# Moving the ternary weight quantisation and two dense phases to later slots of a hand-made schedule

## The edit

The first two quantisations move from half-steps -13 and -12 to 4 and 8, the third from -3 to 20, and the first one's steps are now also two half-steps apart. The qkv phase of batch 1 moves from 9 to 14, and the tok phases of batches 2 and 3 from 18 and 30 to 22 and 34. The zero fill of the last rows of `mixed_rows` is issued at half-step 13 in place of 7.

```diff
 DENSE = (
-    ("tok", 0, -20), ("qkv", 0, -8), ("tok", 1, -4), ("bias", 0, 1), ("bias", 1, 2), ("wq", 0, -13), ("wq", 1, -12),
-    ("wq", 2, -3), ("qkv", 1, 9), ("tok", 2, 18), ("tok", 3, 30), ("qkv", 2, 38), ("o", 0, 54), ("ffn", 0, 61),
+    ("tok", 0, -20), ("qkv", 0, -8), ("tok", 1, -4), ("bias", 0, 1), ("bias", 1, 2), ("wq", 0, 4), ("wq", 1, 8),
+    ("wq", 2, 20), ("qkv", 1, 14), ("tok", 2, 22), ("tok", 3, 34), ("qkv", 2, 38), ("o", 0, 54), ("ffn", 0, 61),
...
 def stretched(phase, i, c):
 
-    return 2 * c if phase == 'wq' and i or phase == 'qkv' and 2 <= i else c
+    return 2 * c if phase == 'wq' or phase == 'qkv' and 2 <= i else c
...
-                    if eta == 7:
+                    if eta == 13:
                         sp.dma_start(acc[N:N + CAP, :].rearrange("(p r) d -> p r d", r=CT), zero_rows[:, :, 0:D]).then_inc(zeroed, 16)
```

## What the kernel has to compute

```python
h  = relu(x[..., 0] @ W0.T) * (x[..., 0] @ W1.T) @ Wo.T      # "tok", fp32, 512 hidden
h  = layernorm(h + attn0(h))                                 # "qkv", "o": 16 heads, window 128
def weight_quant(w):                                         # "wq", for gate, up, down
    scale = 1.0 / clip(mean(abs(w)), EPS, None)
    return clip(round(w * scale), -1.0, 1.0) / scale         # ternary weights
h  = layernorm(h + bitlinear(square(relu(g)) * u, w_down))   # "ffn"; g, u = bitlinear(h, w_gate / w_up)
h  = layernorm(h + attn1(h))                                 # causal attention
# then: top-2 routing to 8 experts (256 -> 1024 -> 256), weighted sum, two layernorms
```

## Where the time went without the edit

| what | value |
|---|---|
| time, median of 3 runs | 936.87 us (934.7 to 940.09) |
| profiled execution: its time, its span | 940.09 us, 938.2 us |
| TensorE matmul busy | 838.0 us, 89% |
| VectorE busy | 513.8 us, 55% |
| ScalarE busy | 434.0 us, 46% |
| GpSimd busy | 342.1 us, 36% |
| chain that ended last | TensorE 69%, VectorE 15%, issue 5%, ScalarE 5% |

### One profiled run, no edit

How to read it: one execution, slowest core, us unless ns; L and a number is a source line. 1 busy time by engine, 2 the same in 40 slices (tenths; PEclk the granted TensorE clock), 3 DMA queues, 4 the chain that set the end, 5 groups by cost and what they waited for, 6 DMA issues and landing times.

```text
span 938.2 us, 14078 instructions
## 1 busy us (share of the span) xinstructions
PE 838.0 (89%) x4784; PEld 537.0 (57%) x4784; DVE 513.8 (55%) x1929; ACT 434.0 (46%) x794; POOL 342.1 (36%) x517
## 2 busy tenths in 40 slices
PE   6999999898898899899999897499999999999920
PEld 2565546555555455355454354267787787887820
DVE  5676335779798798688887763230220221221246
ACT  1525335687787887887566563122112112112006
POOL 6124224635445343233463634620220320321422
PEclk9999999999999899999898997789999999999965
DMA  9662021212211220210333106311514514512342
GB/s 341 210 233 72 24 69 51 61 29 69 70 34 38 69 65 11 64 52 19 114 92 92 48 24 241 109 51 45 152 18 135 151 17 135 147 22 61 35 111 90
DMA packets 58663, 81.48 MB, mean 87 GB/s; under 512 B 8160, under 2 KB 52193, under 8 KB 56160
## 3 DMA queue, kind: packets, MB, share of 16 engines
q1 hardware_dynamic: 49520, 70.48, 23.4%
q0 software_dynamic: 7296, 9.47, 6.0%
q10 hardware_dynamic: 1776, 0.63, 0.3%
HBM read 35.37 MB, written 19.68 MB: 59 GB/s over the span
## 4 chain that ended last, share of the span: by engine, by line
PE 69%; DVE 15%; issue 5%; ACT 5%; POOL 3%; DMA 2%; SPq 0%; ACTq 0%; POOLq 0%; DVEq 0%
PE ps L1562 15%; PE ps L1576 15%; PE ps L956 6%; PE ps L905 5%; PE ps L1002 4%; DVE junk L1156 4%; PE ps L867 4%; PE ps L889 4%; PE ps L1028 3%; PE ps L973 3%; PE ps L922 2%; PE ps L1011 2%; ACT probs L681 1%; DVE sm L1306 1%; PE ps L932 1%
## 5 line engine op out<-in xcount | busy, mean ns | idle before, releaser
L1156 DVE CUSTOM_DVE_ANT_0 junk<-ps,maskb 128x256 bf16<-128x256 f32 (+4 forms) x512 | 200.3, 435 | 74.1 <-PE ps L867 73.8
L681 ACT ACTIVATE probs<-ps 128x512 f32<-128x512 f32 (+1 forms) x304 | 157.3, 552 | 66.9 <-PE ps L889 64.8
L1600 ACT ACTIVATE hTe<-ps,qs 128x640 f32<-128x640 f32 x64 | 50.8, 794 | 221.1 <-PE ps L1562 221.1
L1517 POOL DMA_INDIRECT mixed_rows<-ysb,ids x40 | 62.0, 1551 | 223.9 <-DVE ysb L1675 220.9
L1576 PE MATMUL ps<-ks,hTe 128*128 128x256 f32 x640 | 143.3, 379 | 0.0
L1562 PE MATMUL ps<-dxT,qs 128*128 128x320 f32 x512 | 142.8, 439 | 0.5 <-DVE dxT L1653 0.5
L1576 PEld LDWEIGHTS ps<-ks,hTe 128*128 128x128 f32 x640 | 119.3, 190 | 15.1
L1562 PEld LDWEIGHTS ps<-dxT,qs 128*128 128x128 f32 x512 | 98.5, 193 | 41.0 <-issue 2.0
L889 PE MATMUL ps<-qs,ks 99*128 99x256 bf16 (+4 forms) x512 | 104.0, 289 | 10.8 <-DMA qs<-nrows 5.6
L867 PE MATMUL ps<-ks,qs 96*128 96x256 bf16 (+4 forms) x512 | 106.0, 290 | 2.9 <-DVE nmax L1156 1.4
L905 PE MATMUL ps<-probs,vaug 128*32 128x256 f32 (+4 forms) x1024 | 89.9, 425 | 7.5 <-POOL probs L557 3.8
(11 more groups left out here) (198 smaller groups left out, 1223.8 us busy)
## 6 DMA issues: line engine op xcount, KB each, us to landing
qs<-parts SPq DMA_DIRECT2D x96, 128.0 KB, 2.4
ks<-parts SPq DMA_DIRECT2D x96, 128.0 KB, 2.4
qs<-w SPq DMA_DIRECT2D x8, 1024.0 KB, 9.4
ks<-w SPq DMA_DIRECT2D x8, 1024.0 KB, 4.9
dispatched_rows<-att SPq DMA_DIRECT2D x8, 650.0 KB, 10.6
ks<-dispatched_rows SPq DMA_DIRECT2D x4, 650.0 KB, 7.3
x_sb<-xT SPq DMA_DIRECT2D x8, 256.0 KB, 3.8
mixed_rows<-h SPq DMA_DIRECT2D x4, 512.0 KB, 3.1
```

The source lines that it names most:

```text
L681: act.activation(probs_of(u)[:, heads[0]:heads[-1] + 1, :], turned_bank((u, half, i))[:, 0:len(heads) * w].rearrange("p (j n) -> p j n", n=w),
L1156: ins = dve.tensor_tensor_reduce(out=junk[:, b - (b > V_BANK), a * (hi - lo):(a + 1) * (hi - lo)], in0=score_bank((u, half, i))[:, a * (hi ...
L1517: pool.indirect_dma_start(out=acc, out_offset=bass.IndirectOffsetOnAxis(ap=ids[:, e, t:t + 1], axis=0), in_=ysb[:, e % 2, t, :], in_offset ...
L1600: act.activation(hTe[:, e % 2, m, :].rearrange("p (a n) -> p a n", a=2), ps[:, 2 * (n % 2):2 * (n % 2) + 2, 0:HC], ACT.Silu, bias=b1s[:, e ...
```

## Expected

The prediction took TensorE to set the pace where the change acts. Its terms, +4 - 2.5 - 1, gave about +0.5 us; with a possible clock drop of 1.5 it forecast about +1.5 us, 938.4 us, range 931 to 945.

## On the chip

The edit cost 1.1% of the run time.

The changed kernel takes 946.75 us (945.67 to 950.2, 6 runs) beside 938.17 us (934.7 to 941.84, 6 runs) of the kernel before: a ratio of 1.0113, 95% interval 1.0084 to 1.0142. Run again later on one chip with the kernel before, it gave 947.09 beside 939.49 us, a ratio of 1.0092 (1.0065 to 1.0119). It is slower by about 8 us. The forecast was 938.4 us, range 931 to 945. The profiled execution took 951.39 us, which is above those six runs; its span is 949.6 us. A second trace of the changed kernel, of an execution of 947.85 us, is used beside it where the two differ.

The account below looks back on a forecast made before the run.

Parts of the forecast that it names:

- the term for the new idle: Half-steps 8 to 13, left without a dense phase: TensorE waits for VectorE's maxima and one reduction, about 4 us.
- the 3.5 us that it set against it: Two gains: 2.5 us from tok 3 filling the stretch before o 0, and 1 us in front of the attention.
- What bounds the kernel in front of the attention: In 20:30, before the attention, TensorE sets the pace, with 8.91 us of work.
- the gain there: In front of the attention, removing the quantisations frees at most TensorE's idle near them, some 1 to 2 us.
- The missing dense work as the reason: In half-steps 8 to 13 TensorE has only a few tenths of a microsecond of scores per half-step, so it waits.
- The clock: A drop of TensorE's clock after the new gap would add 1.5 us.
- The 2 to 3 us back in a later stretch: Before o 0, tok 3 ending at half-step 45 fills part of TensorE's 2.39 us idle in 176:184, returning 2 to 3 us.

## Review

### Why the prediction was wrong

The changed kernel is slower by 7.6 to 8.6 us, where 1.5 us were forecast. The main cause is that the weight quantisations moved from where VectorE and ScalarE had room into the attention, where TensorE waits for what those two engines issue behind the quantisations' passes. With the quantisations alone put back in front of the attention, and every other part of the change kept, the kernel took 937.18 us, beside 937.44 us of the kernel before. What the forecast had wrong is the term for the new idle (4 us, which leaves out ScalarE's pass in front of a copy that TensorE needs) and the 3.5 us that it set against it, of which the traces show 0.2 us.

- **What bounds the kernel in front of the attention: right; the gain there: wrong.** I said that TensorE sets the pace and that the quantisations' leaving gives back 1 to 2 us of its idle. Without them VectorE had 7.3 us less to do in 20 to 40 us and TensorE's work there stayed at 18 us. From the token matmul near 24 us behind which all traces can be compared to the first scores it took 26.70 and 26.71 us in the two traces with the quantisations in front and 26.48 to 26.49 us in the six without: 0.2 us gained.
- **The new idle in half-steps 8 to 13: the mechanism partly right, the size wrong.** The new slots leave these half-steps without dense work, and I expected 4 us of idle of TensorE there, from VectorE's maxima and one reduction. The trace has 6.65 us, in waits of 1.93, 0.44, 2.00 and 2.28 us. The last one was not in the sum at all: ScalarE's rounding pass of 2.09 us stands in front of its copy of `actT`, which TensorE needs for the next projection. I had counted the quantisation as VectorE work and ScalarE's pass only as a delay of VectorE. The Trainium skill (Perfetto Trace Analysis, section on the Tensor Engine instruction) says that ScalarE and VectorE are strict FIFOs, queues that are served only in order; the trace agrees, with the copy at 78.58 us, as the pass from 76.58 us, 2.09 us long, ends.
- **The missing dense work as the reason: wrong for the most part.** I put the idle down to the half-steps without dense work. With the dense phases back in their old slots and the quantisations late, the kernel still took 945.12 us (interval 942.2 to 946.6), and TensorE waited 2.78 us for `actT`; a third or a little more of the loss up to half-step 51 went in that trace. With the half-steps left without dense work and the quantisations away, TensorE idled 1.17 us in 68 to 76 us. The place of the passes in the two engines' order decides: moving the second quantisation four half-steps later, with the same passes, took the waits of 1.93 and 2.28 us away and gave 942.8 us (interval 941.8 to 945.9).
- **The clock: right in kind, too small.** I gave 1.5 us to a possible drop of TensorE's clock behind the new idle and counted 1 us of it in. The granted clock was 0.76 in 68 to 76 us and 0.50 in 76 to 84 us, and four fp32 matmuls took 3.75 us instead of 1.96. With 26 unused matmuls in the waits the clock stayed at 1.0 and the kernel took 945.04 us, 2.05 us less than the changed kernel on the same chip, though the two intervals overlap; from the first scores to half-step 51 it took 121.76 and 121.67 us, and the changed kernel 124.64 and 123.45 us. 0.50 is 1.2 GHz, 1.0 is 2.4 GHz. The Trainium skill (TensorE: Matmul & The Clock Gate, section "What's actually happening") says that this gate has just these two levels; the rows agree, with 0.50 through all of 76 to 84 us, and the 0.76 of 68 to 76 us comes apart into 1.00 until 72.0 us and 0.50 from 72.6 us.
- **The 2 to 3 us back in a later stretch: wrong, from a misread place.** I expected the fourth batch's token phase (tok 3, which now ends at half-step 45 and not 41) to fill a thin stretch before half-step 54, and took TensorE's idle of 2.39 us in 176 to 184 us of the kernel before for it. The transpositions of the maxima, one in eight half-steps, date it: in the kernel before half-step 51 is at 165.32 us, 59 at 176.10 us and 67 at 188.07 us, so the idle is at the start of ffn 0, which begins at half-step 61.

```profile
165.32 0.24 PE L874 MATMUL ps<-identb,nparts 128*48 128x128 bf16 x1
...
176.10 0.24 PE L874 MATMUL ps<-identb,nparts 128*48 128x128 bf16 x1
```

In 165.3 to 176.1 us TensorE is busy all 10.80 us, and there was nothing to fill. From 59 to 67 the kernel before and the changed kernel read:

```profile
176.10:188.10 12.00, 9.61 (x87) 5.92 (x86) 10.81 (x57) 9.65 (x21) 7.44 (x16) 0.86 0.34 90
```

```profile
185.90:199.10 13.20, 10.92 (x87) 6.61 (x86) 10.82 (x57) 10.12 (x21) 7.88 (x16) 0.74 0.38 101
```

The idle is there in both (2.39 and 2.28 us). The clock differs, but not by the change: the same stretch took 12.04 us at 0.86 in the second trace of the changed kernel, 13.08 us (175.28 to 188.36) with the quantisations back in front, and 11.31 us (183.05 to 194.36) with them late and TensorE kept busy.

Put together: of my terms +4 for the new idle, -2.5 for the later stretch, -1 in front of the attention and 1 for the clock, the first should have been 6 to 7 (6.65 us of idle less 0.51 us that the kernel before has there; by the start of qkv 1's first projection 7.3 us), the second nil, the third 0.2 and the fourth 2 to 3. That gives +8 to +10 us, and 7.6 to 8.6 us were measured.

The third quantisation's share was not measured by itself, as no kernel moved it alone, but the trace leaves it none up to half-step 51: between 92 and 175 us TensorE's only idle times, 0.65 and 0.55 us in front of token matmuls, are the same two that the kernel before has (0.55 and 0.65 us) and the one with the quantisations back in front too.

### What to carry to other kernels

Work that moves to an engine off the critical path is free only where the critical engine doesn't wait for what stands behind that work on its engine. Before a long pass is moved, look on every engine that it uses for the first instruction behind it that the bounding engine waits for; here a 2.09 us pass on ScalarE and two of 1.2 us on VectorE turned into idle of TensorE, for the most part even with dense work beside them. Date every stretch of a trace by an event that carries its step number before an idle time is booked to a step.

### What the runs showed of the hardware

The clock fell though none of TensorE's idle times from 60 to 92 us was longer than 2.28 us in the first trace of the changed kernel and 2.41 us in the second. In the first trace the transposes at 72.64 us already take 1.09 us for four (eight took 1.18 us in the kernel before), and the only idle time over half a microsecond until then, from 60 us on, is the 1.93 us in front of 71.31 us; the work between was short bf16 scores. In the second trace of the same kernel those transposes (73.55 us) still took 0.68 us, and the fall shows only in the next four (76.64 us, 1.09 us), behind a wait of 2.41 us: its moment differs from one execution to the next. The clock then stayed at 0.50 through 76 to 84 us with TensorE busy for 5.72 of 8 us, and by 86.58 us in the first trace, with no idle from 79.74 us on, two score matmuls took 0.33 us again and not 0.53. The 26 matmuls of 128x512 bf16 in the same waits, 1.89 us for eight, held it at 1.0. So a run of short waits, 1.93, 0.44, 2.00 and 2.28 us, cost 6.65 us by itself and 2 to 3 us more by the clock.
